# Contexts of two batches arrive transposed by transfers of single elements, and the order lists are written anew

## The edit

The stages ("ctxT", 2) and ("ctxT", 3) leave the lists of TensorE and VectorE. In their place ScalarE issues two transfers from HBM in the stage "gatemem", one for batch 2 and one for batch 3, that write ctxT directly. The source is read with its two axes exchanged, so that neighbouring elements of a row of ctxT lie 512 bytes apart in HBM; each transfer carries 128x384 elements of four bytes. The context in its plain form still arrives as before, and so do the hot tiles and the contexts of batches 0 and 1. The first use of batch 2 or 3 waits for its transfer. All four lists are written anew; most stages keep their neighbourhood, and some move by a few places (among them "splito" on GpSimd, "mask", "rms" and "v" on ScalarE, "gate" and "k" on TensorE, "split1", "split2" and "x2hat" on VectorE).

```diff
@@ TENSOR_ORDER, the beginning
-    ("branch", "PE"), ("v", "hot", 0, 0), ("v", "hot", 0, 1), ("ctxT", 1), ("k", "hot", 0), ("ctxT", 2), ("weights",),
-    ("spread", "ctx", 0, 0), ("xT", 1), ("gatemem",), ("u", 0), ("k", "hot", 2), ("gate", 0), ("y", 1),
-    ("k", "hot", 1), ("scores", "ctx", 1, 0), ("v", "hot", 2, 0), ("k", "hot", 3), ("k", "hot", 5), ("k", "hot", 4),
-    ("xhT", 0), ("k", "hot", 6), ("k", "hot", 7), ("xT", 2), ("spread", "ctx", 1, 0), ("q", 0, 0), ("v", "hot", 1, 1),
+    ("branch", "PE"), ("v", "hot", 0, 0), ("v", "hot", 0, 1), ("k", "hot", 0), ("weights",), ("ctxT", 1),
+    ("spread", "ctx", 0, 0), ("xT", 1), ("gatemem",), ("u", 0), ("k", "hot", 2), ("k", "hot", 1), ("k", "hot", 3),
+    ("gate", 0), ("v", "hot", 2, 0), ("y", 1), ("scores", "ctx", 1, 0), ("k", "hot", 5), ("k", "hot", 4), ("xhT", 0),
+    ("k", "hot", 6), ("k", "hot", 7), ("spread", "ctx", 1, 0), ("xT", 2), ("q", 0, 0), ("v", "hot", 1, 1),
...
-    ("scores", "head", 1, 0), ("av", 0, 2), ("wo", 0, 1), ("q", 1, 1), ("ctxT", 3), ("spread", "head", 0, 3),
+    ("scores", "head", 1, 0), ("av", 0, 2), ("v", "hot", 2, 1), ("wo", 0, 1), ("spread", "head", 0, 3), ("q", 1, 1),
...
@@ semaphores
+        keys_in = {b: sem(f"keys_in{b}") for b in (2, 3)}
@@ ScalarE
                     elif kind == "gatemem":
                         sc.wait_ge(pe["gatem"], 1)
                         nc.scalar.copy(gate_mem_pair[:, HI, 0:D], path.bank(st)[:, 0:D]).then_inc(act["gatew"], 1)
+                        with nc.allow_non_contiguous_dma(reason="the context comes transposed"):
+                            for b in (2, 3):
+                                sc.dma_start(ctxT[:, b, 0:HOT * P], ctx_in[b, 0:HOT * P, :].rearrange("m e -> e m")
+                                             ).then_inc(keys_in[b], 16)
                         sc.wait_ge(w_in["bgate"], 16)
@@ TensorE, scores of block 0
                                 if t == 0:
                                     te.wait_ge(act["y"], path.at[("y", b)])
-                                    te.wait_ge(dve["ctxT"], max(path.at[("ctxT", b)], path.hot_keys_in() if b else 0))
+                                    if b > 1:
+                                        te.wait_ge(keys_in[b], 16)
+                                        te.wait_ge(dve["ctxT"], path.hot_keys_in())
+                                    else:
+                                        te.wait_ge(dve["ctxT"], max(path.at[("ctxT", b)], path.hot_keys_in() if b else 0))
```

More of the change, by code:

```diff
@@ L50 @@
+    ("spread", "ctx", 0, 0), ("xT", 1), ("gatemem",), ("u", 0), ("k", "hot", 2), ("k", "hot", 1), ("k", "hot", 3),
+    ("gate", 0), ("v", "hot", 2, 0), ("y", 1), ("scores", "ctx", 1, 0), ("k", "hot", 5), ("k", "hot", 4), ("xhT", 0),
+    ("k", "hot", 6), ("k", "hot", 7), ("spread", "ctx", 1, 0), ("xT", 2), ("q", 0, 0), ("v", "hot", 1, 1),
     ("scores", "head", 0, 0), ("q", 0, 1), ("u", 1), ("scores", "head", 0, 1), ("q", 0, 2), ("spread", "head", 0, 0),
-    ("gate", 1), ("avlo", 0, 0), ("scores", "head", 0, 2), ("av", 0, 0), ("v", "hot", 1, 0), ("q", 0, 3),
+    ("gate", 1), ("v", "hot", 1, 0), ("avlo", 0, 0), ("scores", "head", 0, 2), ("av", 0, 0), ("q", 0, 3),
@@ L52 @@
     ("spread", "head", 0, 1), ("wo", 0, 0), ("xhT", 1), ("avlo", 0, 1), ("scores", "head", 0, 3), ("av", 0, 1),
     ("y", 2), ("q", 1, 0), ("scores", "ctx", 2, 0), ("spread", "head", 0, 2), ("q", 1, 2), ("avlo", 0, 2),
-    ("scores", "head", 1, 0), ("av", 0, 2), ("wo", 0, 1), ("q", 1, 1), ("ctxT", 3), ("spread", "head", 0, 3),
-    ("xT", 3), ("spread", "ctx", 2, 0), ("v", "hot", 2, 1), ("spread", "head", 1, 0), ("u", 2), ("avlo", 0, 3),
-    ("scores", "head", 1, 1), ("av", 0, 3), ("gate", 2), ("avlo", 1, 0), ("scores", "head", 1, 2), ("av", 1, 0),
@@ L57 @@
[L57 to L66, removed]
@@ L67 @@
-    ("ff1", 0, 1), ("avlo", 3, 0), ("scores", "head", 3, 2), ("av", 3, 0), ("ff1", 0, 2), ("ff1", 0, 0),
-    ("avlo", 3, 1), ("scores", "head", 3, 3), ("av", 3, 1), ("wo", 3, 0), ("ff1", 0, 3), ("spread", "head", 3, 2),
[4 rows of a table removed]
+    ("scores", "head", 1, 0), ("av", 0, 2), ("v", "hot", 2, 1), ("wo", 0, 1), ("spread", "head", 0, 3), ("q", 1, 1),
+    ("spread", "ctx", 2, 0), ("xT", 3), ("spread", "head", 1, 0), ("u", 2), ("avlo", 0, 3), ("scores", "head", 1, 1),
+    ("av", 0, 3), ("gate", 2), ("avlo", 1, 0), ("scores", "head", 1, 2), ("av", 1, 0), ("wo", 0, 2), ("wo", 0, 3),
@@ new lines @@
+    ("q", 1, 3), ("y", 3), ("spread", "head", 1, 1), ("xhT", 2), ("avlo", 1, 1), ("scores", "head", 1, 3),
+    ("av", 1, 1), ("wo", 1, 0), ("q", 2, 0), ("spread", "head", 1, 2), ("scores", "ctx", 3, 0),
+    ("spread", "head", 1, 3), ("q", 2, 2), ("avlo", 1, 2), ("scores", "head", 2, 0), ("av", 1, 2), ("wo", 1, 1),
+    ("q", 2, 1), ("spread", "ctx", 3, 0), ("wo", 1, 2), ("spread", "head", 2, 0), ("v", "hot", 3, 0), ("avlo", 1, 3),
+    ("scores", "head", 2, 1), ("av", 1, 3), ("u", 3), ("avlo", 2, 0), ("scores", "head", 2, 2), ("av", 2, 0),
@@ new lines @@
+    ("wo", 1, 3), ("v", "hot", 3, 1), ("gate", 3), ("q", 2, 3), ("wo", 2, 0), ("spread", "head", 2, 1),
+    ("spread", "head", 2, 2), ("xhT", 3), ("avlo", 2, 1), ("scores", "head", 2, 3), ("av", 2, 1), ("q", 3, 0),
+    ("q", 3, 1), ("avlo", 2, 2), ("scores", "head", 3, 0), ("av", 2, 2), ("h2T", 0, 0), ("wo", 2, 1),
+    ("spread", "head", 2, 3), ("wo", 2, 2), ("avlo", 2, 3), ("scores", "head", 3, 1), ("av", 2, 3), ("q", 3, 2),
+    ("h2T", 0, 1), ("q", 3, 3), ("spread", "head", 3, 0), ("wo", 2, 3), ("spread", "head", 3, 1), ("ff1", 0, 1),
@@ L73 @@
+    ("avlo", 3, 0), ("scores", "head", 3, 2), ("av", 3, 0), ("ff1", 0, 2), ("ff1", 0, 0), ("avlo", 3, 1),
[5 rows of a table added]
 )
 SCALAR_ORDER = (
[L77 to L94, removed]
[5 rows of a table removed]
+    ("wmem",), ("xT", 0), ("xpair",), ("y", 0), ("branch", "ACT"), ("splitv",), ("splitk",), ("hotpair",),
@@ new lines @@
+    ("exp", "ctx", 0, 0), ("v", "hot", 0, 0), ("k", "hot", 0), ("weights",), ("spread", "ctx", 0, 0), ("xT", 1),
+    ("gatemem",), ("k", "hot", 2), ("u", 0), ("v", "hot", 0, 1), ("splitq", 0), ("splitq", 1), ("mask",),
+    ("k", "hot", 1), ("gate", 0), ("y", 1), ("v", "hot", 2, 0), ("v", "hot", 1, 1), ("fuse", 0), ("exp", "ctx", 1, 0),
+    ("k", "hot", 3), ("k", "hot", 5), ("xhT", 0), ("k", "hot", 4), ("k", "hot", 6), ("splito", 0), ("splito", 1),
+    ("xT", 2), ("spread", "ctx", 1, 0), ("exp", "head", 0, 0), ("u", 1), ("exp", "head", 0, 1), ("rms", 0),
@@ new lines @@
+    ("spread", "head", 0, 0), ("gate", 1), ("fuse", 1), ("v", "hot", 1, 0), ("av", 0, 0), ("spread", "head", 0, 1),
+    ("v", "hot", 2, 1), ("exp", "head", 0, 2), ("xhT", 1), ("av", 0, 1), ("y", 2), ("exp", "head", 0, 3),
+    ("spread", "head", 0, 2), ("exp", "ctx", 2, 0), ("av", 0, 2), ("exp", "head", 1, 0), ("spread", "head", 0, 3),
+    ("spread", "ctx", 2, 0), ("xT", 3), ("spread", "head", 1, 0), ("u", 2), ("av", 0, 3), ("gate", 2), ("fuse", 2),
+    ("exp", "head", 1, 1), ("av", 1, 0), ("exp", "head", 1, 2), ("spread", "head", 1, 1), ("xhT", 2), ("av", 1, 1),
@@ new lines @@
+    ("y", 3), ("exp", "head", 1, 3), ("spread", "head", 1, 2), ("exp", "ctx", 3, 0), ("spread", "head", 1, 3),
+    ("rms", 1), ("av", 1, 2), ("exp", "head", 2, 0), ("spread", "ctx", 3, 0), ("spread", "head", 2, 0), ("av", 1, 3),
+    ("v", "hot", 3, 0), ("exp", "head", 2, 1), ("u", 3), ("av", 2, 0), ("exp", "head", 2, 2), ("split1", 0),
+    ("gate", 3), ("fuse", 3), ("spread", "head", 2, 1), ("spread", "head", 2, 2), ("xhT", 3), ("av", 2, 1),
+    ("exp", "head", 2, 3), ("av", 2, 2), ("h2T", 0, 0), ("split1", 1), ("spread", "head", 2, 3), ("rms", 2),
@@ L100 @@
+    ("exp", "head", 3, 0), ("av", 2, 3), ("exp", "head", 3, 1), ("h2T", 0, 1), ("spread", "head", 3, 0),
+    ("spread", "head", 3, 1), ("split2", 0), ("split2", 1), ("av", 3, 0), ("exp", "head", 3, 2), ("ff1", 0, 1),
+    ("av", 3, 1), ("exp", "head", 3, 3), ("v", "hot", 3, 1), ("spread", "head", 3, 2), ("ff1", 0, 2), ("ff1", 0, 0),
[3 rows of a table added]
 )
@@ L104 @@
     ("wmem",), ("any",), ("xT", 0), ("ctxT", 0), ("xpair",), ("flag",), ("branch", "DVE"), ("ctxT", "hot"),
[L105 to L118, removed]
@@ L119 @@
-    ("wo", 0, 3), ("spread", "head", 1, 1), ("xhT", 2), ("norm", "head", 1, 2), ("scores", "head", 1, 3),
-    ("av", 1, 1), ("norm", "head", 1, 3), ("spread", "head", 1, 2), ("q", 2, 0), ("scores", "ctx", 3, 0),
-    ("spread", "head", 1, 3), ("norm", "ctx", 3, 0), ("v", "hot", 3, 0), ("scores", "head", 2, 0), ("av", 1, 2),
-    ("q", 2, 2), ("norm", "head", 2, 0), ("q", 2, 1), ("spread", "ctx", 3, 0), ("spread", "head", 2, 0),
-    ("scores", "head", 2, 1), ("av", 1, 3), ("ln2", 0), ("v", "hot", 3, 1), ("wo", 1, 0), ("wo", 1, 1), ("wo", 1, 2),
@@ L124 @@
-    ("norm", "head", 2, 1), ("u", 3), ("scores", "head", 2, 2), ("wo", 1, 3), ("wo", 2, 0), ("av", 2, 0), ("ln2", 1),
-    ("norm", "head", 2, 2), ("gate", 3), ("rms", 3), ("q", 2, 3), ("spread", "head", 2, 1), ("xhat", 3),
```

(55 more changed lines are left out.)

## The computation

```
# block 0: attention of x over the projected context, a gate, rmsnorm
memory_proj = ctx @ W_mem.T                     # 512 x 256
attn = softmax(x @ memory_proj.T / sqrt(256))   # 256 x 512
mc = attn @ memory_proj
x = rmsnorm(x + sigmoid(concat(x, mc) @ W_gate.T + b_gate) * mc) * norm_w
# block 1: 16 heads of 64 over the same context, with a mask of keys
q = layernorm(x) @ Wq / 8 ;  k, v = split(ctx @ Wkv)
x = x + tanh(attn_gate) * (softmax(where(mask, q @ k.T, lowest)) @ v) @ Wo
x = x + tanh(ff_gate) * gelu(layernorm(x) @ W1) @ W2
```

## Where the time went without the edit

| | |
|---|---|
| median of three | 219.4 us |
| the profiled execution | 219.83 us, span 218.0 us |
| TensorE matmul busy | 202.5 us, 93% of the span |
| VectorE busy | 152.2 us, 70% |
| ScalarE busy | 134.3 us, 62% |
| GpSimd busy | 73.3 us, 34% |
| chain that ended last | PE 60%, DVE 15%, ACT 12%, issue 5%, POOL 4%, DMA 2% |
| granted TensorE clock | 0.992 of full |
| DMA packets | 9300, 10.11 MB |

### Profiler output for the unedited kernel

One profiled execution on the slowest core, in us unless ns is written; L12 is line 12 of the kernel. 1 busy time (PEld: TensorE's weight loads), 2 busy tenths in 40 slices (PEclk: granted clock), 3 DMA queues, 4 the chain that ended last, 5 costly groups with the idle time before them and its releaser, 6 DMA issues.

```text
span 218.0 us, 5222 instructions
## 1 busy us (share of the span) xinstructions
PE 202.5 (93%) x1868; PEld 169.1 (78%) x1868; DVE 152.2 (70%) x529; ACT 134.3 (62%) x416; POOL 73.3 (34%) x74
## 2 busy tenths in 40 slices
PE   7879999997999999799999879999996999999993
PEld 3448877895879889688968858888784889988993
DVE  2599996779887779877569989997683674524410
ACT  4476659783896438684768646776999650248400
POOL 2042061494074302266403716783463001400000
PEclk9999999999999999999999999999997999999999
DMA  6993230006000000000000000050000000200011
GB/s 208 340 328 136 68 129 2 3 0 195 0 2 3 0 5 5 0 2 3 0 5 3 0 0 5 3 162 30 5 2 0 3 0 0 78 24 0 3 51 56
DMA packets 9300, 10.11 MB, mean 46 GB/s; under 512 B 1330, under 2 KB 8116, under 8 KB 9268
## 3 DMA queue, kind: packets, MB, share of 16 engines
q1 hardware_dynamic: 8468, 9.32, 13.1%
q10 hardware_dynamic: 800, 0.39, 0.6%
HBM read 8.66 MB, written 1.05 MB: 45 GB/s over the span
## 4 chain that ended last, share of the span: by engine, by line
PE 60%; DVE 15%; ACT 12%; issue 5%; POOL 4%; DMA 2%; ACTq 1%; POOLq 0%; DVEq 0%
PE bank L529 37%; PE spread_banks L1358 7%; ACT expd L780 6%; PE bank L1325 4%; PE spread_banks L1477 3%; DVE expd L1014 3%; PE bank L1309 2%; PE bank L1368 2%; DMA ctx_sb<-in_ctx_dram 2%; POOL probs L646 1%; ACT L877 1%; DVE stats L910 1%; DVE x_sb L1053 1%; DVE fused L1043 1%; DVE fused L1041 1%
## 5 line engine op out<-in xcount | busy, mean ns | idle before, releaser
L646 POOL TENSOR_TENSOR probs<-expd,row_rcp 128x512 f32<-128x512 f32 x39 | 41.6, 1081 | 55.0 <-DVE row_rcp L1024 53.8
L780 ACT ACTIVATE expd<-expd,neg_max 128x128 f32<-128x128 f32 x128 | 49.6, 390 | 3.7 <-DVE neg_max L1014 3.7
L1014 DVE CUSTOM_DVE_ANT_0 expd<-bank,mask_bias 128x128 f32<-128x128 f32 x128 | 28.2, 285 | 7.3 <-PE bank L1325 7.2
L529 PE MATMUL bank<-wo_pair,oT_pair 128*128 128x256 f32 x192 | 26.5, 288 | 0.0
L529 PE MATMUL bank<-xhT_pair,wq_pair 128*128 128x256 f32 x192 | 25.8, 287 | 0.3 <-DVE xhT_pair L1084 0.3
L529 PEld LDWEIGHTS bank<-wo_pair,oT_pair 128*128 128x128 f32 x192 | 23.8, 190 | 2.3 <-issue 2.3
L529 PEld LDWEIGHTS bank<-xhT_pair,wq_pair 128*128 128x128 f32 x192 | 23.9, 191 | 2.1 <-issue 1.1
L1358 PE MATMUL spread_banks<-ident,probs 128*128 128x128 f32 x160 | 22.0, 275 | 3.5 <-DVE oT_pair L1124 1.6
L780 ACT ACTIVATION_READ_ACCUMULATOR expd<-expd,neg_max 128x1 f32 x128 | 24.1, 188 | 0.0
L529 PE MATMUL bank<-wq_pair,gelu_pair 128*128 128x256 f32 x192 | 23.7, 283 | 0.0
L529 PEld LDWEIGHTS bank<-wq_pair,gelu_pair 128*128 128x128 f32 x192 | 23.4, 192 | 0.1
(11 more groups left out here) (164 smaller groups left out, 359.9 us busy)
## 6 DMA issues: line engine op xcount, KB each, us to landing
stage<-in_L_xattn_W_dram SPq DMA_DIRECT2D x2, 1024.0 KB, 5.9
x_sb<-in_x_dram SPq DMA_DIRECT2D x4, 256.0 KB, 7.4
wkv_sb<-in_L_xattn_Wkv_dram SPq DMA_DIRECT2D x2, 512.0 KB, 5.2
stage<-in_L_xattn_Wq_dram SPq DMA_DIRECT2D x1, 1024.0 KB, 8.2
stage<-in_L_xattn_Wo_dram SPq DMA_DIRECT2D x1, 1024.0 KB, 5.9
out_dram<-x_sb SPq DMA_DIRECT2D x8, 128.0 KB, 2.3
ctx_sb<-in_ctx_dram SPq DMA_DIRECT2D x4, 192.0 KB, 6.1
probs<-in_L_xattn_W_gate_dram SPq DMA_DIRECT2D x1, 512.0 KB, 7.3
```

What stands on the lines that cost most here:

```text
L529: last = nc.tensor.matmul(bank_ap, lhs(a), rhs(c), start=start and n == 0, stop=stop and n == 2)
L646: nc.gpsimd.tensor_tensor(probs[:, r, :].rearrange("p (h k) -> p h k", h=hb), expd[:, r, :].rearrange("p (h k) -> p h k", h=hb), row_rcp[: ...
L780: last = nc.scalar.activation(here, here, ACT.Exp, bias=neg_max[:, r, h:h + 1], scale=-1.0, accum_out=row_sum[:, r, h:h + 1])
L1014: last = nc.vector.tensor_tensor_reduce(expd[:, r, h * w:(h + 1) * w], SC[n % 2][:, h * w:(h + 1) * w], mask_bias[:, first:first + w], -1. ...
```

## Expected

TensorE's in-order list was taken to set the pace, provided the transfers land in time. The sum was 219.4 - 0.7 - 0.5 - 0.3 = 217.9 us, range 216.0 to 240.

## Measured

The kernel now needs 12.9% more time.

The changed kernel takes 247.38 us (median of four, 245.81 to 249.36) against 219.16 us before. The ratio is 1.129, 95% interval 1.119 to 1.140: 28 us slower.

The account below looks back on a forecast made before the run.

Parts of the forecast that it names:

- ScalarE's two issues: Issuing the two new transfers on ScalarE: an estimated 1 us, in a stretch with much idle time.
- the data would land in time: Transfers issued at about 19.3 us land before the block-0 scores that need them, at 61.0 and 96.8 us.
- 4 ns for a packet of no size: DMA cost read from a line through packets of 488 bytes (26 ns) and 1,100 bytes (54 ns).
- 13.6 ns: Time available per element for batch 2's transfer to land before its scores: 41.7 us in all.
- 12 us a batch: Landing time of each batch's element transfer, from about 4 ns for a packet of no size.
- The rival named: A four-byte packet costs 26 ns: 80 us a batch, batch 3 lands at 179 us, kernel about 300 us; slower had 0.40.
- about 234 us: Kernel time if an element costs 15 ns, with the transfers still some 15 us late.
- The chance of 0.40: Chance given to a slower kernel; faster by over 0.3% also had 0.40, within 0.3% had 0.20.
- The load of Wo: Issued next on the same 16 DMA engines; would also be late if the element transfers were late.
- 1.2 us to the missing transposes and copies: Gain from removed work: 0.7 us of TensorE transposes, and about half of 1.1 us of VectorE copies, taken as 0.5.
- another 0.3 us: A further 0.3 us subtracted in the sum, with no source stated.
- may save or lose a microsecond: The lists' effect elsewhere, as the rest of the chain passes through ScalarE and VectorE: a microsecond either way.

## Review

### Why the prediction was wrong

**What decided: ScalarE was held at the second issue.** The prediction gave ScalarE's two issues an estimated 1 us, in a stretch with idle time, and put them at nothing in its sum. They took 30.3 us: 0.374 for the first, 29.94 for the second. This is the step that failed. With both transfers issued by SyncE, nothing else changed in the program, the kernel took 215.91 us instead of 247.38. The prediction names no source for its 1 us. Ordinary loads would suggest it: in the kernel before, SyncE issues one right behind the other, in 0.37 to 1.4 us each, while earlier ones are still in flight. The first transfer of 49,152 elements was issued as fast; the second was not. SyncE was held just as long, 32.2 us, and after it another 29.4 us at its next issue, the ordinary load of W1; but SyncE had nothing else to do, and W1 landed at 90.8 us, before its first use at 117.1.

The loss adds up from the kernels measured: 31.5 us for ScalarE's hold (247.38 - 215.91), less 3.2 us that the new lists gain by themselves (219.4 - 216.17), less 0.3 us between the kernel with the lists alone and the one where SyncE issues the transfers. That is 28.0 us.

**How 30 us of one engine became 28 us of the kernel.** ScalarE was busy 62% of the kernel before, and 6.2 of the 11 us from 14 to 25 us, which looks like room. But it runs in order, and uT_pair, needed at once by VectorE and TensorE, stood behind the held issue. The gate products began at 50.18 us; with SyncE issuing, at 21.08 us, 29.1 us sooner. Then TensorE's clock added to it, shown by the first of these products in order of time, the changed kernel ahead of the one where SyncE issues:

```profile
50.18 1.62 PE L529 MATMUL bank<-gate_mem_pair,uT_pair 128*128 128x512 f32 x3 [28.81 <-DVE uT_pair L944]
51.60 0.41 PE L1392 MATMUL bank<-bgate_parts,ones_r 128*128 128x256 f32 x1
51.81 1.48 PE L529 MATMUL bank<-gate_xT_pair,xT_pair_even 128*128 128x256 f32 x6
```

```profile
21.08 0.86 PE L529 MATMUL bank<-gate_mem_pair,uT_pair 128*128 128x512 f32 x3
21.77 0.28 PE L1391 MATMUL bank<-bgate_parts,ones_r 128*128 128x256 f32 x1
21.89 0.88 PE L529 MATMUL bank<-gate_xT_pair,xT_pair_even 128*128 128x256 f32 x6
```

After 29 us without work the granted clock was 0.50, the lower level of 1.2 GHz, as the windows of the changed kernel show (stretch, its length, busy time of each engine, granted clock, DMA share, GB/s):

```profile
46.00:48.00 2.00, 0.00 (x0) 0.00 (x0) 0.00 (x0) 0.03 (x1) 0.00 (x0) 0.50 0.84 3
...
52.00:54.00 2.00, 2.00 (x10) 1.81 (x9) 1.76 (x3) 1.19 (x3) 0.00 (x0) 0.50 1.13 16
54.00:56.00 2.00, 2.00 (x12) 1.81 (x11) 0.59 (x2) 0.34 (x1) 0.00 (x0) 0.76 1.18 29
56.00:58.00 2.00, 1.48 (x9) 1.08 (x8) 1.75 (x5) 0.98 (x4) 0.00 (x0) 1.00 1.24 203
```

The whole batch of gate products took 5.3 us (50.18 to 55.47) instead of 3.1 us (21.08 to 24.13), 2.2 us more. 29.1 + 2.2 = 31.3 us, and the spans of the two kernels differ by 244.2 - 213.1 = 31.1 us. The Trainium skill has these two levels too ("TensorE: Matmul & The Clock Gate", Part 1, the lower one after idling), and the trace agrees.

**That the data would land in time was right, with the size off.** The prediction drew a line through packets of 488 and 1,100 bytes and read 4 ns for a packet of no size; it allowed up to 13.6 ns. Both sizes, 488 and 1,100 bytes, were averages over unlike packets: of the 9,300 packets before, 1,330 were under 512 bytes. The first batch landed 32.1 us after its issue, 10.4 ns for each of 3,072 elements per DMA engine, 2.6 times the estimate. The second followed 34.7 us later. That was still in time. With the first transfer issued by ScalarE at 18.2 us and the second put off to 50.4, batch 2 landed at 56.2 us, 12.4 ns an element, and its scores began at 61.7: a margin of 5.5 us, not the 30 us that 12 us a batch had promised. With SyncE issuing at 24.0 us it was there at 58.4 us and its scores began at 58.87: 0.5 us. The Trainium skill gives a plain transfer that transposes by its strides as 19 times slower than the hardware's own transposing transfer ("DMA: Bandwidth & Descriptors", Rules for kernel authors); no run here shows the latter.

**The rival named was the wrong one.** "A packet of four bytes costs as much as one of 488, 26 ns" puts the loss into late data, near 300 us. In the changed kernel the data were not waited for: batch 3 landed at 84.4 us and was used at 124.8. By the prediction's own measure (share of the queue, over its packets) a packet took 15 ns: 38.2% of 16 x 244.2 us over 99,136. At 15 ns an element it had feared about 234 us, with the data 15 us late; but packets overlapped on an engine (the DMA share is 1.77 from 20 to 46 us), so that an element cost 10.4 ns of elapsed time. The loss came before any consumer, at the issue. That a queue holds the engine that feeds it was not among the ways considered. The chance of 0.40 that the prediction gave to a slower kernel rested on late data, which did not occur; that the kernel was slower does not bear it out.

**The load of Wo was not what was feared.** Issued by SyncE while ScalarE's element transfer was in flight, with the second transfer put off to 50.4 us, it took 8.8 us to land instead of 5.9, and was issued in 0.37 us. So the other queue was not held. In the changed kernel it was issued at 53.0 us instead of 24.4, since ScalarE's part in splitting Wq stood behind the hold.

**The gain of the change was sized in the wrong place.** The prediction gave 1.2 us to the missing transposes and copies, and took off another 0.3 us that it does not explain; what is left for it is the lists, which "may save or lose a microsecond". With the transposes put back and the new lists kept, the kernel took 216.17 us, 3.2 us less than before; with the transfers besides, issued by SyncE, 215.91. So the lists carry the gain, some ten times that term, and the 1.2 us of the transposes come out as 0.26 us, within the spread. In the traces the lists alone lead the kernel before by 1.2 us where the block-0 scores of batch 3 begin (96.6 to 95.4), 1.8 us at the last scores of the heads (157.1 to 155.3) and 3.4 us at the last product with W2 (214.3 to 210.9). The last product with Wo moved from 181.6 to 176.2 us, and a stretch at a lower granted clock (0.66 from 165 to 170 us) is gone. The clock is the smaller part: the two executions of the kernel before at a clock of 0.998 or more took 218.45 and 218.67 us, 0.7 and 1.0 us under its median of 219.4, and the lists alone give 216.17. Which move of the lists does most of it was not tried.

### What to carry to other kernels

Before a long transfer of single elements is issued, ask what stands behind its issue, and behind the next one, in that engine's program: here the first was free, and the next issue on that queue, an ordinary load too, held the engine until the first was nearly through, 10 to 12 ns for each element per DMA engine. Issue them from an engine with nothing to do, or space them by the landing time. And a chain that passes through an engine at 62% busy need not have slack there: look at what follows in its order, not at its share.

### What the runs showed of the hardware that was not expected

- After a transfer of single elements, the next issue on the same queue is held until that transfer is nearly through: 29.9 us behind 49,152 elements, 16.1 us behind 24,576, 32.2 us on SyncE's queue. It need not be a transfer of elements: an ordinary load of 1024 KB was held 29.4 us behind one, and landed 33.8 us after its issue. Put off by 32.2 us, a second one was held only 4.5 us. In these five the hold ended 1.2 to 1.8 us before the transfer in front landed. The number of elements waiting does not explain it, since 49,152 were taken in 0.374 us while two transfers with as many between them were not. Why the queue does this is open.
- The other queue is not held meanwhile: SyncE issued the load of Wo in 0.37 us.
- A batch of 49,152 elements of four bytes landed in 31.8 to 38.0 us when it was first on its queue, 10.4 to 12.4 ns for each element per DMA engine; 196,608 bytes in 32.1 us is 6.1 GB/s. The recorded time of one such packet is longer, 15 ns on average in the changed kernel, since packets overlap. By the same measure the second queue's packets before the change took 26 ns, at 488 bytes on average.
